# Linear attention with the tokens on the partitions: one denominator per head, the quotient turned by TensorE

## The chip, the cores and the metric

One core of a Trainium2 chip. The number compared is the device time of one execution of the whole program in microseconds: 1557.59 us before, the median of 3 runs (1555.89 to 1557.72).

## The reference, cut to what matters

Four blocks in a row, each added to x (32 sequences of 56 tokens, 256 features): a linear cross attention over a context of 32 x 1500 rows, a mixture of experts, a softmax attention over the same context, and a quantized network. The change touches only the first:

```
q = feature(layernorm(x) @ Wq.T)             # feature(t) = t + 1 if t > 0 else exp(t)
gate = sigmoid(layernorm(x) @ Wg.T + bg)
k, v = split(ctx @ Wkv.T);  k = feature(k)
summary = einsum('bhsd,bhse->bhde', k, v)    # 16 heads of 16 features
k_sum = k.sum over s
attn = (q @ summary) / (q . k_sum + 1e-6)    # one denominator for each token and head
x = x + (attn * gate) @ Wo.T
```

## The kernel before, in words

The first stage, `linear_attention`, takes the first 745 us. Two sequences make a pair: sequence h of pair p has its tokens in columns 64h to 64h+55 of a 128-column tile. Sixteen pairs are worked on, the first and the last written out, the fourteen between in a loop (`over_pairs`). A pair has 12 steps j, and each step takes 2 x 125 rows of the context (6 steps for each sequence).

Every engine runs its own instruction list and waits on semaphores. In step j, TensorE (`body` from L421) does the key matmuls of step j+2 (`keys`, L335: 12 matmuls, f32 split into high and low parts, lines L55 to L57, into ps_k), then the key sums of step j (`key_sums`, L348: 12 matmuls into ps_g or ps_t), and then at fixed steps small f32 work:

- step 0 `sums_transpose` of the odd sequence of the pair before (L375, 4 transposes), step 1 its `summary` (L383, 4 matmuls), step 2 its `attend` (L391), step 5 `project_out` (L400) of the pair before;
- step 6 `sums_transpose` of the even sequence of this pair, after a wait for `x_ready` (L444); step 7 `summary`; step 8 `norm_transpose` (L406); step 9 `queries_gates` (L412, 8 matmuls); step 11 `attend` of the even sequence.

In `attend` the summary, spread into a 128x128 tile kv that is zero off the heads' 16x16 blocks, is stationary and the 64 query columns move, for each of two halves k of the features; the same is done with ks, the key sums spread over 16 columns for each head, so that each denominator comes out 16 times. A f32 matmul leaves two records in the trace.

ScalarE makes the high parts (`context_high` L486, `feature_high` L511, `row_high` L503), the exponentials (L492, L494) and copies the sums. GpSimd makes the low parts ctx_lo of each step (`row_low`, L268) and cT_lo of the even steps (`context_low`, L276), in the order row_low(j+2) after context_low(j+3). VectorE (`body` from L680) does for each step `feature` (L612, fk), `context_low` of the odd steps (L594), `feature_low` (L618, fk_lo) and `turn_squares` (L603), and between them: `spread_summary` (L620) at steps 2 and 8, ahead of `feature`; `denominators` (L631) at step 3, `gated` (L637) at step 4, `residual` (L645) at step 6, `norm` (L652) at step 7 and `query_features` (L656) at step 10, all but the first ahead of `feature_low`.

keys(j) waits for cT_lo(j), from GpSimd for even j; key_sums(j) for fk_lo(j) and ctx_lo(j). ctx_lo(j) waits for ScalarE's `row_high`, which stands behind `feature_high` and `key_exp` in ScalarE's list, and `feature_high` waits for VectorE's fk. SyncE issues the loads; in this stage they store the transposed context and fetch it back.

Of the kernel before, what the change touches and what calls it, by code (L numbers as in the profile page):

```python
# [59 lines left out]
def linear_attention(nc, mem, dram):  # L60

    with ExitStack() as ctx:
# [43 lines left out]
        kv = sb("kv", [P, DC, P])  # L106
        ks = sb("ks", [P, DC, P])
# [5 lines left out]
        den = sb("den", [P, DC, P])  # L113
# [20 lines left out]

        def w_view(i):

            if i == 0:
                return ps_g[:, 0, :].rearrange("p (c d) -> p c d", c=DC)
            return x_view if i % 2 == 1 else ps_y[:, :].rearrange("p (c d) -> p c d", c=DC)
# [10 lines left out]
        att_done, att_step, ag_ready = sem("att_done"), sem("att_step"), sem("gated_ready")  # L150
        out_done, x_ready = sem("out_done"), sem("x1_ready")
# [170 lines left out]
        def _(pe):  # L322
# [68 lines left out]
            def attend(b, h, pairs):  # L391
                pe.wait_ge(kv_ready, b + 1)
                pe.wait_ge(q_ready, pairs)
                cols = slice(h * HALF, (h + 1) * HALF)
                for k in range(DC):
                    nc.tensor.matmul(y_view[:, k, 0, cols], kv[:, k, :], qT[:, k, cols], start=True, stop=True)
                    last = nc.tensor.matmul(y_view[:, k, 1, cols], ks[:, k, :], qT[:, k, cols], start=True, stop=True)
                last.then_inc(att_done, 1)

            def project_out(pairs):  # L400
                pe.wait_ge(ag_ready, pairs)
                for k in range(DC):
                    last = nc.tensor.matmul(ps_x[:, 0:D], ag[:, k, :], mem["woT"][:, k, :], start=k == 0, stop=k == DC - 1)
# [17 lines left out]
            def body(p, first, last):  # L421
                for j in range(JP):
# [8 lines left out]
                    if not first:  # L431
# [4 lines left out]
                        elif j == 2:  # L436
                            attend(p * 2 - 1, 1, p)
                        elif j == 5:
                            project_out(p)
                    if j == NJ:  # L440
                        if first:
                            pe.wait_ge(w_copied, 4)
                        else:
                            pe.wait_ge(x_ready, p)  # L444
# [6 lines left out]
                    elif j == NJ + 3:  # L451
                        if not first:
                            pe.wait_ge(ag_ready, p)
                        queries_gates(p)
                    elif j == NJ + 5:
                        attend(p * 2, 0, p + 1)
# [12 lines left out]
            attend(B - 1, 1, NP)  # L469
# [117 lines left out]
        def _(dve):  # L587
# [32 lines left out]
            def spread_summary(b):  # L620
                if isinstance(b, int) and b == 0:
                    dve.wait_ge(mask_steps, 4)
                dve.wait_ge(kv_done, b + 1)
                for k in range(DC):
                    nc.vector.tensor_tensor(kv[:, k, :], ps_x[:, k * P:(k + 1) * P], mem["head_mask"][:, :], ALU.mult)
                    last = nc.vector.tensor_scalar(ks[:, k, :], mem["head_mask"][:, :], gsum[:, k, D:D + 1], None, ALU.mult)
                last.then_inc(kv_ready, 1)

            ATT_STEPS = 5

            def denominators(q):  # L631
# [1422 lines left out]
```

## Time and profile before

| what | value |
|---|---|
| the profiled execution's own time | 1557.81 us |
| its span, first to last instruction | 1556.0 us |
| TensorE matmul busy, whole span | 91% |
| VectorE / ScalarE / GpSimd busy, whole span | 82% / 66% / 43% |
| in the stretch from 300 to 400 us: TensorE, VectorE, ScalarE, GpSimd busy | 95.66, 89.40, 80.56, 50.82 us |
| granted TensorE clock in that stretch | 1.00 |
| DMA engines' share in that stretch | 0.78 |
| the two reciprocals of the denominators, whole span | 15.3 and 15.0 us |
| VectorE waiting for ScalarE's fk_hi, in one turn of the pair loop | 3.5 us |

The span starts 0 at the first instruction. Busy time of TensorE is not its time at peak, since matmuls overlap; what decides is where it waits, and the start of one block to the start of the next. A wait for several semaphores is put down to the one that came last.

### The profile page before, as it was taken

The page shows a single profiled execution, that of the slowest core. Times are in us where ns is not written, and L with a number is a line of the kernel's source. Part 1 is how long each engine was busy: PE and PEld are TensorE (multiplying, and loading weights), DVE is VectorE, ACT ScalarE, POOL GpSimd, SP SyncE. Part 2 cuts the span into 40 slices and gives each one's busy share as a digit, 9 for nine tenths or more (in the row PEclk, how much of TensorE's full clock was granted, in tenths as well). Part 3 has the DMA queues.
Part 4 walks back from the last instruction along what each step waited for, and adds up shares of the span by engine and source line. Part 5 has one row for each costly group of instructions (what it writes and reads, how often), then busy time and mean ns, then how long its engine had stood idle before and what let it go on. Part 6 is the DMA issues. An engine that isn't in the chain of part 4 may idle for free. (4 is left out here: it accounts for less than half of the span.)

```text
span 1556.0 us, 35734 instructions
## 1 busy us (share of the span) xinstructions
PE 1414.9 (91%) x11191; PEld 1243.4 (80%) x11191; DVE 1275.1 (82%) x2992; ACT 1026.7 (66%) x2154; POOL 674.6 (43%) x952
## 2 busy tenths in 40 slices
PE   7899999999999999998439999999987999999994
PEld 6899999999999999998429999999974555655552
DVE  5888888888989888886879999999955677777774
ACT  5778787888787888886428777777743443544441
POOL 3355555545454554553534444444433333343321
PEclk9999999999999999999659999999998999999997
DMA  7678777777777777873255676776657477666730
GB/s 167 166 204 219 217 211 215 209 214 207 219 202 221 202 222 203 221 207 106 67 189 180 202 237 211 224 229 207 211 140 164 103 179 182 154 156 164 185 89 9
DMA packets 166517, 284.57 MB, mean 183 GB/s; under 512 B 13076, under 2 KB 122988, under 8 KB 166473
## 3 DMA queue, kind: packets, MB, share of 16 engines
q1 hardware_dynamic: 157209, 268.82, 62.1%
q0 software_dynamic: 3552, 9.70, 3.2%
q10 hardware_dynamic: 5712, 5.51, 1.0%
q8 instruction: 21, 0.34, 0.1%
q14 instruction: 23, 0.19, 0.0%
HBM read 227.36 MB, written 56.62 MB: 183 GB/s over the span
## 5 line engine op out<-in xcount | busy, mean ns | idle before, releaser
L268 POOL TENSOR_TENSOR ctx_lo<-ctx_first,ctx_hi 125x512 fp32r<-125x512 f32 x192 | 238.2, 1240 | 370.0 <-ACT ctx_hi L503 369.9
L55 PE MATMUL ps_k<-wk_hi,cT_hi 128*128 128x256 f32 x768 | 230.3, 300 | 18.2 <-POOL cT_lo L276 13.2
L618 DVE TENSOR_TENSOR fk_lo<-fk,fk_hi 125x512 fp32r<-125x512 f32 x192 | 183.7, 957 | 55.6 <-ACT fk_hi L511 52.3
L56 PE MATMUL ps_k<-wk_lo,cT_hi 128*128 128x256 f32 x768 | 215.3, 280 | 0.0
L57 PE MATMUL ps_k<-wk_hi,cT_lo 128*128 128x256 f32 x768 | 215.3, 280 | 0.0
L511 ACT ACTIVATE fk_hi<-fk 125x512 fp32r<-125x512 f32 x192 | 120.5, 628 | 120.2 <-DVE fk L612 120.2
L1158 POOL CAST wo_hi<-wo 128x256 fp32r<-128x256 f32 x231 | 109.7, 479 | 175.0 <-PE ps_h L57 175.0
L55 PEld LDWEIGHTS ps_k<-wk_hi,cT_hi 128*128 128x128 f32 x768 | 145.8, 190 | 27.8 <-issue 25.3
L1274 ACT ACTIVATE ex_h<-ps_h,bias 128x256 f32<-128x256 f32 x231 | 109.9, 476 | 74.8 <-PE ps_h L57 69.0
L1727 ACT ACTIVATE ctxT<-c_ps_t 128x500 f32<-128x500 f32 x147 | 84.2, 586 | 107.7 <-PE c_ps_t L1567 107.0
L56 PEld LDWEIGHTS ps_k<-wk_lo,cT_hi 128*128 128x128 f32 x768 | 146.0, 190 | 0.0
L57 PEld LDWEIGHTS ps_k<-wk_hi,cT_lo 128*128 128x128 f32 x768 | 146.0, 190 | 0.0
L603 DVE STREAM_TRANSPOSE squares<-ctx_first 128x256 f32<-128x256 f32 x360 | 137.1, 417 | 0.9 <-DMA ctxT<-squares 0.6
L55 PE MATMUL ps_h<-ex_xT_hi,wi_hi 128*128 128x256 f32 x462 | 131.7, 285 | 2.1 <-DVE ex_xT_lo L1297 1.4
L612 DVE SCALAR_TENSOR_TENSOR fk<-ps_k,ek 125x512 f32<-125x512 f32 x192 | 126.1, 657 | 7.6 <-ACT ek L494 7.6
L55 PE MATMUL ps_y<-wo_hi,hT_hi 128*128 128x256 f32 x462 | 131.2, 284 | 0.0
L57 PE MATMUL ps_h<-ex_xT_hi,wi_lo 128*128 128x256 f32 x462 | 130.9, 283 | 0.0
L56 PE MATMUL ps_h<-ex_xT_lo,wi_hi 128*128 128x256 f32 x462 | 130.8, 283 | 0.0
L56 PE MATMUL ps_y<-wo_lo,hT_hi 128*128 128x256 f32 x462 | 129.0, 279 | 0.0
L57 PE MATMUL ps_y<-wo_hi,hT_lo 128*128 128x256 f32 x462 | 128.7, 279 | 0.0
L1302 DVE TENSOR_TENSOR wi_lo<-wi,wi_hi 128x256 fp32r<-128x256 f32 x231 | 127.5, 555 | 0.0
L494 ACT ACTIVATE ek<-ek 125x512 f32<-125x512 f32 x192 | 121.3, 632 | 6.1
(322 smaller groups left out, 4506.1 us busy)
## 6 DMA issues: line engine op xcount, KB each, us to landing
ctxT<-squares SPq DMA_DIRECT2D x240, 192.0 KB, 3.2
cT_in<-ctxT SPq DMA_DIRECT2D x60, 768.0 KB, 4.7
ctx_first<-in_ctx SPq DMA_DIRECT2D x63, 672.0 KB
wi<-in_L_ffn_Wi SPq DMA_DIRECT2D x21, 1408.0 KB, 7.2
wo<-in_L_ffn_Wo SPq DMA_DIRECT2D x21, 1408.0 KB, 9.0
ctx_second<-in_ctx SPq DMA_DIRECT2D x24, 896.0 KB
c_ctx<-in_ctx SPq DMA_DIRECT2D x24, 896.0 KB
rows_out<-ex_y ACTq DMA_DIRECT2D x21, 256.0 KB, 7.2
```

Of the source, the lines that this page charges most:

```text
L55: nc.tensor.matmul(out, lhs[0], rhs[0], start=start, stop=False)
L56: nc.tensor.matmul(out, lhs[0], rhs[1], start=False, stop=False)
L57: return nc.tensor.matmul(out, lhs[1], rhs[0], start=False, stop=stop)
L268: nc.gpsimd.tensor_tensor(mem["ctx_lo"][:, j % 3, :, 0:D], rows(j), mem["ctx_hi"][:, j % 3, :, 0:D], ALU.subtract).then_inc(clo_done, 1)
L494: nc.scalar.activation(ek[:, j % 2], ek[:, j % 2], ACT.Exp, scale=-1.0).then_inc(e_done, 1)
L511: nc.scalar.activation(fk_hi[:, j % 2], fk[:, j % 2], ACT.Copy).then_inc(fhi_done, 1)
L603: last = nc.vector.transpose(squares[u % 2][:, :, c + i, :], ctx_in[u][:, c + i, :].rearrange("p (n s) -> p n s", s=Q))
L612: nc.vector.scalar_tensor_tensor(fk[:, j % 2], k_view(j), 0.0, ek[:, j % 2], ALU.max, ALU.add)\
L618: nc.vector.tensor_tensor(fk_lo[:, j % 2], fk[:, j % 2], fk_hi[:, j % 2], ALU.subtract).then_inc(flo_done, 1)
L1158: nc.gpsimd.tensor_copy(wo_hi[:, j, :], wo[u % 2][:, j, :]).then_inc(wo_hi_done, 1)
L1274: nc.scalar.activation(h[:, bank(par, j), :], ps_h[bank(par, j)][:, 0:UR], ACT.Gelu, bias=bias[par][:, j:j + 1])\
L1302: V.tensor_tensor(wi_lo[:, :, cols], wi[par][:, :, cols], wi_hi[:, :, cols], ALU.subtract)\
```

## The change

The tokens come to lie on the partitions. In the new `attend`, called once for each pair, the 64 query columns of each sequence are stationary, and a tile kvs[h] moves: 128 columns of spread summary with 8 more behind them, in which each head's key sums stand once. The output is 128 tokens by 136 columns for each k, of which 8 are the denominators. Each sequence of a pair has its own kvs. VectorE adds the epsilon to the 16 denominators, inverts them, and multiplies with a broadcast over 16 columns, into att; `turn_attention` transposes att back on TensorE, and `gated` multiplies with the gate. The projection goes to the second half of ps_y instead of ps_x, so `sums_transpose` no longer waits for the residual, and `queries_gates` does.

```diff
--- before.py
+++ after.py
@@ -103,14 +103,15 @@
         fk_hi, fk_lo = sb("fk_hi", [SP_, 2, 2, D], F32R), sb("fk_lo", [SP_, 2, 2, D], F32R)
         gsum = sb("gsum", [P, DC, GW])
         gsumT = sb("gsumT", [P, DC, D])
-        kv = sb("kv", [P, DC, P])
-        ks = sb("ks", [P, DC, P])
+        NH = P // HD
+        kvs = [sb(f"kvs{h}", [P, DC, P + NH]) for h in range(2)]
         xn = sb("xn", [P, D])
         xnT = sb("xnT", [P, DC, P])
         eq = sb("eq", [P, 2, DC, P])
         qT = sb("qT", [P, DC, P])
         gate = sb("gate", [P, DC, P])
-        den = sb("den", [P, DC, P])
+        den = sb("den", [P, DC, NH])
+        att = sb("att", [P, DC, P])
         ag = sb("ag", [P, DC, P])
 
         ps_t = pb("ps_t", [P, DC, 512])
@@ -131,6 +132,9 @@
         def g_view(p, h):
 
             return ps_g if h == 1 or isinstance(p, int) and p == 0 else ps_t
+
+        att_view = ps_y[:, :].rearrange("p (k d) -> p k d", k=DC)[:, :, 0:P + NH]
+        head_cols = mem["head_mask"][:, :].rearrange("p (g e) -> p g e", e=HD)[:, :, 0]
 
         def w_view(i):
 
@@ -148,6 +152,7 @@
         gT_done, gT_copied = sem("gsumT_done"), sem("gsumT_copied")
         kv_done, kv_ready = sem("kv_done"), sem("kv_ready")
         att_done, att_step, ag_ready = sem("att_done"), sem("att_step"), sem("gated_ready")
+        att_ready, attT_done = sem("att_ready"), sem("attT_done")
         out_done, x_ready = sem("out_done"), sem("x1_ready")
         xn_ready, xnT_done, xnT_copied = sem("xn_ready"), sem("xnT_done"), sem("xnT_copied")
         qg_done, qg_exp, q_step, q_ready = sem("qg_done"), sem("qg_exp"), sem("q_step"), sem("q_ready")
@@ -388,19 +393,25 @@
                                                 mem["wvT"][:, c, k * P:(k + 1) * P], start=c == 0, stop=c == DC - 1)
                 last.then_inc(kv_done, 1)
 
-            def attend(b, h, pairs):
-                pe.wait_ge(kv_ready, b + 1)
+            def attend(pairs):
+                pe.wait_ge(kv_ready, pairs * 2)
                 pe.wait_ge(q_ready, pairs)
-                cols = slice(h * HALF, (h + 1) * HALF)
                 for k in range(DC):
-                    nc.tensor.matmul(y_view[:, k, 0, cols], kv[:, k, :], qT[:, k, cols], start=True, stop=True)
-                    last = nc.tensor.matmul(y_view[:, k, 1, cols], ks[:, k, :], qT[:, k, cols], start=True, stop=True)
+                    for h in range(2):
+                        cols = slice(h * HALF, (h + 1) * HALF)
+                        last = nc.tensor.matmul(att_view[cols, k, :], qT[:, k, cols], kvs[h][:, k, :], start=True, stop=True)
                 last.then_inc(att_done, 1)
+
+            def turn_attention(pairs):
+                pe.wait_ge(att_ready, pairs)
+                for k in range(DC):
+                    last = nc.tensor.transpose(ps_y[:, k * P:(k + 1) * P], att[:, k, :], mem["ident"][:, :])
+                last.then_inc(attT_done, 1)
 
             def project_out(pairs):
                 pe.wait_ge(ag_ready, pairs)
                 for k in range(DC):
-                    last = nc.tensor.matmul(ps_x[:, 0:D], ag[:, k, :], mem["woT"][:, k, :], start=k == 0, stop=k == DC - 1)
+                    last = nc.tensor.matmul(ps_y[:, D:2 * D], ag[:, k, :], mem["woT"][:, k, :], start=k == 0, stop=k == DC - 1)
                 last.then_inc(out_done, 1)
 
             def norm_transpose(p):
@@ -434,14 +445,14 @@
                         elif j == 1:
                             summary(p * 2 - 1)
                         elif j == 2:
-                            attend(p * 2 - 1, 1, p)
-                        elif j == 5:
+                            attend(p)
+                        elif j == 4:
+                            turn_attention(p)
+                        elif j == 6:
                             project_out(p)
                     if j == NJ:
                         if first:
                             pe.wait_ge(w_copied, 4)
-                        else:
-                            pe.wait_ge(x_ready, p)
                         sums_transpose(p * 2)
                     elif j == NJ + 1:
                         summary(p * 2)
@@ -450,10 +461,8 @@
                         norm_transpose(p)
                     elif j == NJ + 3:
                         if not first:
-                            pe.wait_ge(ag_ready, p)
+                            pe.wait_ge(x_ready, p)
                         queries_gates(p)
-                    elif j == NJ + 5:
-                        attend(p * 2, 0, p + 1)
 
             pe.wait_ge(ident_ready, 1)
             transpose_context(0, 0)
@@ -466,7 +475,8 @@
             over_pairs(pe, body)
             sums_transpose(B - 1)
             summary(B - 1)
-            attend(B - 1, 1, NP)
+            attend(NP)
+            turn_attention(NP)
             project_out(NP)
 
         @block.scalar
@@ -617,34 +627,37 @@
                 dve.wait_ge(fhi_done, p * JP + j + 1)
                 nc.vector.tensor_tensor(fk_lo[:, j % 2], fk[:, j % 2], fk_hi[:, j % 2], ALU.subtract).then_inc(flo_done, 1)
 
-            def spread_summary(b):
+            def spread_summary(b, h):
                 if isinstance(b, int) and b == 0:
                     dve.wait_ge(mask_steps, 4)
                 dve.wait_ge(kv_done, b + 1)
+                to = kvs[h]
+                nc.vector.tensor_tensor(to[:, :, 0:P], ps_x[:, 0:D].rearrange("p (k d) -> p k d", k=DC),
+                                        mem["head_mask"][:, :].unsqueeze(1).to_broadcast([P, DC, P]), ALU.mult)
                 for k in range(DC):
-                    nc.vector.tensor_tensor(kv[:, k, :], ps_x[:, k * P:(k + 1) * P], mem["head_mask"][:, :], ALU.mult)
-                    last = nc.vector.tensor_scalar(ks[:, k, :], mem["head_mask"][:, :], gsum[:, k, D:D + 1], None, ALU.mult)
+                    last = nc.vector.tensor_scalar(to[:, k, P:P + NH], head_cols, gsum[:, k, D:D + 1], None, ALU.mult)
                 last.then_inc(kv_ready, 1)
 
-            ATT_STEPS = 5
-
-            def denominators(q):
-                dve.wait_ge(att_done, q * 2 + 2)
-                nc.vector.tensor_scalar(den[:, :, :], y_view[:, :, 1, :], ATT_EPS, None, ALU.add).then_inc(att_step, 1)
+            ATT_STEPS = 2
+
+            def attention(q):
+                dve.wait_ge(att_done, q + 1)
+                nc.vector.tensor_scalar(den[:, :, :], att_view[:, :, P:P + NH], ATT_EPS, None, ALU.add).then_inc(att_step, 1)
                 dve.wait_ge(att_step, q * ATT_STEPS + 1)
-                nc.vector.reciprocal(den[:, 0, :], den[:, 0, :]).then_inc(att_step, 1)
+                nc.vector.reciprocal(den[:, :, :], den[:, :, :]).then_inc(att_step, 1)
+                dve.wait_ge(att_step, q * ATT_STEPS + 2)
+                nc.vector.tensor_tensor(att[:, :, :].rearrange("p k (g e) -> p k g e", e=HD),
+                                        att_view[:, :, 0:P].rearrange("p k (g e) -> p k g e", e=HD),
+                                        den[:, :, :].unsqueeze(3).to_broadcast([P, DC, NH, HD]), ALU.mult).then_inc(att_ready, 1)
 
             def gated(q):
-                nc.vector.reciprocal(den[:, 1, :], den[:, 1, :]).then_inc(att_step, 1)
-                dve.wait_ge(att_step, q * ATT_STEPS + 3)
-                nc.vector.tensor_tensor(ag[:, :, :], y_view[:, :, 0, :], den[:, :, :], ALU.mult).then_inc(att_step, 1)
-                dve.wait_ge(att_step, q * ATT_STEPS + 4)
-                nc.vector.tensor_tensor(ag[:, :, :], ag[:, :, :], gate[:, :, :], ALU.mult).then_inc(ag_ready, 1)
-                nc.vector.engine_nop().then_inc(att_step, 1)
+                dve.wait_ge(attT_done, q + 1)
+                nc.vector.tensor_tensor(ag[:, :, :], ps_y[:, 0:D].rearrange("p (k d) -> p k d", k=DC), gate[:, :, :], ALU.mult)\
+                    .then_inc(ag_ready, 1)
 
             def residual(q):
                 dve.wait_ge(out_done, q + 1)
-                nc.vector.tensor_tensor(mem["xs"][:, q, :], ps_x[:, 0:D], mem["xs"][:, q, :], ALU.add).then_inc(x_ready, 1)
+                nc.vector.tensor_tensor(mem["xs"][:, q, :], ps_y[:, D:2 * D], mem["xs"][:, q, :], ALU.add).then_inc(x_ready, 1)
                 dve.wait_ge(x_ready, q + 1)
                 nc.vector.memset(mem["wait_slot"][:, 0:1], 0.0)
                 nc.vector.bn_stats(mem["x1_bn"][:, q, :], mem["xs"][:, q, :])
@@ -682,19 +695,19 @@
                     if first and j == NJ + 1:
                         row_scales()
                     if j == 2 and not first:
-                        spread_summary(p * 2 - 1)
+                        spread_summary(p * 2 - 1, 1)
                     elif j == NJ + 2:
-                        spread_summary(p * 2)
+                        spread_summary(p * 2, 0)
                     if not (last and j + 1 >= JP):
                         feature(p, j + 1)
                     if by_hand(p, j + AHEAD_T) or (j + AHEAD_T) % 2 and not (last and j + AHEAD_T >= JP):
                         context_low(p, j + AHEAD_T)
                     if not first:
                         if j == 3:
-                            denominators(p - 1)
-                        elif j == 4:
+                            attention(p - 1)
+                        elif j == 5:
                             gated(p - 1)
-                        elif j == NJ:
+                        elif j == NJ + 1:
                             residual(p - 1)
                     if first and j in STATS_AT:
                         row_statistics(STATS_AT[j])
@@ -728,8 +741,8 @@
             context_low(0, 2)
             feature_low(0, 0)
             over_pairs(dve, body)
-            spread_summary(B - 1)
-            denominators(NP - 1)
+            spread_summary(B - 1, 1)
+            attention(NP - 1)
             gated(NP - 1)
             residual(NP - 1)
 
```

## Rows read from the trace of the kernel before

**Rows 1.** Timeline of TensorE: start us, duration us, engine, line, operation.

```profile
287.91 0.36 PE L55 MATMUL ps_k<-wk_hi,cT_hi 128*128 128x256 f32 x1
...
301.46 0.36 PE L55 MATMUL ps_k<-wk_hi,cT_hi 128*128 128x256 f32 x1
...
304.38 0.33 PE L396 MATMUL ps_y<-qT,kv 128*128 128x64 f32 x2
...
305.19 0.36 PE L55 MATMUL ps_k<-wk_hi,cT_hi 128*128 128x256 f32 x1
...
309.11 0.39 PE L55 MATMUL ps_k<-wk_hi,cT_hi 128*128 128x256 f32 x1 [0.86 <-POOL cT_lo L276]
...
315.37 1.03 PE L403 MATMUL ps_x<-woT,ag 128*128 128x256 f32 x4
316.20 0.38 PE L55 MATMUL ps_k<-wk_hi,cT_hi 128*128 128x256 f32 x1
...
332.01 0.36 PE L55 MATMUL ps_k<-wk_hi,cT_hi 128*128 128x256 f32 x1
```

**Rows 2.** Waits in one turn, 298.3 to 342.4: us in total, times, longest.

```profile
PE ps_k L55 <- POOL cT_lo L276: 0.9, 1, 0.9
...
PE ps_x L379 <- DVE xs L647: 0.4, 1, 0.4
...
PE ps_k L55 <- DVE cT_lo L594: 0.3, 1, 0.3
PE ps_t L55 <- DVE fk_lo L618: 0.2, 1, 0.2
```

**Rows 3.** Timeline of GpSimd, 299 to 317.

```profile
299.81 1.29 POOL L276 TENSOR_TENSOR cT_lo<-cT_in,cT_hi 128x512 fp32r<-128x512 f32 x1
301.86 1.20 POOL L268 TENSOR_TENSOR ctx_lo<-ctx_first,ctx_hi 125x512 fp32r<-125x512 f32 x1 [0.76 <-ACT ctx_hi L503]
306.54 1.21 POOL L268 TENSOR_TENSOR ctx_lo<-ctx_first,ctx_hi 125x512 fp32r<-125x512 f32 x1 [3.49 <-ACT ctx_hi L503]
307.70 1.28 POOL L276 TENSOR_TENSOR cT_lo<-cT_in,cT_hi 128x512 fp32r<-128x512 f32 x1
...
313.20 1.63 POOL L268 TENSOR_TENSOR ctx_lo<-ctx_first,ctx_hi 125x512 fp32r<-125x512 f32 x1 [2.62 <-ACT ctx_hi L503]
314.79 1.28 POOL L276 TENSOR_TENSOR cT_lo<-cT_in,cT_hi 128x512 fp32r<-128x512 f32 x1
```

**Rows 4.** Timeline of VectorE, 300 to 314.

```profile
300.14 1.52 DVE L618 TENSOR_TENSOR fk_lo<-fk,fk_hi 125x512 fp32r<-125x512 f32 x1 [1.07 <-ACT fk_hi L511]
...
302.44 0.69 DVE L626 TENSOR_SCALAR ks<-head_mask,gsum 128x128 f32<-128x128 f32 x1
...
303.45 0.68 DVE L612 SCALAR_TENSOR_TENSOR fk<-ps_k,ek 125x512 f32<-125x512 f32 x1
...
308.01 1.51 DVE L618 TENSOR_TENSOR fk_lo<-fk,fk_hi 125x512 fp32r<-125x512 f32 x1
...
313.09 0.69 DVE L618 TENSOR_TENSOR fk_lo<-fk,fk_hi 125x512 fp32r<-125x512 f32 x1
```

**Rows 5.** Timeline of ScalarE, one line.

```profile
304.16 0.63 ACT L511 ACTIVATE fk_hi<-fk 125x512 fp32r<-125x512 f32 x1 [1.87 <-DVE fk L612]
```

**Rows 6.** Timeline of TensorE in the third stage, matmuls with 64 stationary columns.

```profile
1262.08 1.95 PE L1610 MATMUL c_ps_r<-c_ctx,probsT 125*64 125x256 f32 x16
...
1265.13 1.08 PE L1610 MATMUL c_ps_r<-c_ctx,probsT 125*64 125x256 f32 x8
```

**Rows 7.** Groups of VectorE's instructions by form: count, busy us, mean ns.

```profile
L635 DVE RECIPROCAL den<-den 128x128 f32<-128x128 f32 x16 | 15.3, 953 | 0.6
...
L934 DVE RECIPROCAL r_rstd<-r_var_eps 128x16 f32<-128x16 f32 x1 | 0.3, 253 | 0.1
```

**Rows 8.** Timeline of TensorE at the end of the stage.

```profile
737.16 0.62 PE L396 MATMUL ps_y<-qT,kv 128*128 128x64 f32 x2 [0.97 <-DVE ks L626]
...
742.29 2.08 PE L403 MATMUL ps_x<-woT,ag 128*128 128x256 f32 x4 [3.24 <-DVE ag L642]
```

## The prediction

> **What bounds the kernel now.** I read the busy time by stretch first (table of the profile), then the waits of one turn of the pair loop, then the timelines of the four engines in that turn, then the end of the stage. The change touches only the linear attention, the first 745 us. A turn (one pair of batches, 12 steps j) lasts 332.01 - 287.91 = 44.10 us [rows 1]; I write keys(j) for the key matmuls of step j, which TensorE issues two steps ahead.
>
> TensorE is busy nearly throughout, but it is not alone in setting the pace: in a turn it stands still 0.9 us for cT_lo of GpSimd, 0.4 us for the residual sum before `sums_transpose`, 0.3 us for cT_lo of VectorE and 0.2 us for fk_lo, 1.8 us in all [rows 2]. The reader should then see how narrow the other places are. cT_lo of even steps comes from GpSimd: for keys(4) it ends at 299.81 + 1.29 = 301.10, TensorE starts at 301.46 [rows 1, 3]; for keys(6) at 308.98, TensorE starts at 309.11 after waiting; for keys(8) at 314.79 + 1.28 = 316.07, TensorE starts at 316.20. So a chain of ScalarE, VectorE and GpSimd runs through the whole first half of the turn 0.1 to 0.4 us ahead of TensorE. Work taken from TensorE there gives at most that much; the rest has to come from the chain.
>
> The chain from keys(4) to keys(6), read backwards: cT_lo at 307.70, ctx_lo at 306.54 [rows 3], behind ScalarE's ctx_hi, ek and fk_hi from 304.16, which waited 1.87 us for fk [rows 5]; fk at 303.45, behind the spreading of the summary (four instructions; the first ks at 302.44 took 0.69 us), behind fk_lo at 300.14, which took 1.52 instead of 0.69 us [rows 4]. GpSimd's cT_lo ran from 299.81 to 301.10, and fk_lo ended 0.56 us after it: the two engines did not work side by side. The same shows for ks: GpSimd ran from 301.86 to 303.06 [rows 3], ks ended at 303.13.
>
> **The change, part by part.**
>
> *Attention matmuls.* Before, two calls of `attend` (steps 2 and 11), each 305.19 - 304.38 = 0.81 us [rows 1]. After, one call at step 2: four matmuls with 64 stationary columns, in two halves of the columns, and 136 moving columns. The nearest rows are the readouts of the third stage, 64 stationary and 256 moving columns: x16 records 1.95 us, x8 records 1.08 us [rows 6], so 0.87 us for 8 records and 0.21 us fixed. At 136 columns I scale 0.87 by 136/256 to 0.46, plus 0.21: 0.67 us. Ends: 0.46 (nothing fixed) and 1.08 (the 256-column block as it is). I take 0.7. The Trainium skill, TensorEngine Tiling (Array Packing), Key Properties, says that a change of tiling mode drains TensorE, which speaks against this change. By that rule the block costs its fixed part at both ends, 0.9 us at worst as an estimate; without it 0.5.
>
> *Turning the quotient.* Two 128x128 transposes in step 4, a quarter of `summary`'s record count; 4 records of project_out with 256 columns take 0.83 us [rows 1], so 2 shorter ones lie between 0.1 and 0.4 us; I take 0.25. They wait for att, which VectorE finishes in step 3, over 3 us earlier: no wait. TensorE's work falls by 1.62 - 0.7 - 0.25 = 0.7 us a turn.
>
> *Spreading the summary*, twice a turn. Four instructions become one 128x256 product out of PSUM and two of 8 columns. The first I put at 0.4 us: fk, also out of PSUM, takes 0.68 for 512 columns [rows 4], and a start is paid in any case. The small ones are bounded below by almost nothing and above by the wait for GpSimd. Seen from the row, ks ended 0.07 us after GpSimd's ctx_lo, and this was a wait and not its own work; the small ones would start at 302.7, GpSimd is busy until 303.06, so the group ends at about 303.25, with 0.1 us for each of the two, instead of 303.45: 0.2 us. If they do not wait, it ends at about 302.9: 0.5 us. I take 0.2, since the operation is the same one. The Trainium skill, Advanced Engine Details and Errata, VectorE Performance Modes, says that an SBUF-to-SBUF instruction with even dimensions takes two read ports, and that such instructions and GpSimd's block each other; 8 columns are even. By that rule it is 0.2, by the arithmetic of the element count 0.5.
>
> *Denominators.* Before: one sum of 256 columns, two reciprocals of 128 columns at 0.95 us each, two products of 256 [rows 7], at 0.4 us for each 256 columns 3.1 us. After: a sum and a reciprocal of 16 columns (the latter 0.25 us [rows 7]), and two products, 1.3 us at most. VectorE is not the bound on the whole; what counts is where the time sat. `gated` in step 4 (a reciprocal and two products, 1.8 us) pushed fk_lo(5) to 313.09 [rows 4]; GpSimd's ctx_lo for keys(8), started 313.20, then took 1.63 instead of 1.21 us [rows 3], and TensorE waited 0.2 us for fk_lo. In step 5, where the one product left goes, feature_low waits for ScalarE's fk_hi in any case, which covers its 0.4 us; without that cover it would cost the 0.4. Gained on the chain: 0.4 us.
>
> *Moves.* `project_out` from step 5 to 6, the residual from 6 to 7, TensorE's wait for the residual from `sums_transpose` (step 6) to `queries_gates` (step 9), by when it has been met for long: 0.4 us of waiting goes. Behind the residual in VectorE's queue stand norm, fk_lo(8) and cT_lo(11); the residual's 0.8 us (a 256-column sum and the statistics, 0.4 us each by the same scale) only changes places with work of step 7. While VectorE does these, TensorE has two steps, a summary and six transposes to do before keys(11), and this is what covers them; if the projection came late, each 0.1 us of lateness would stand in front of fk_lo(8). Queues of SP and GpSimd are not passed; no DMA is touched.
>
> **The sum, by segments of the turn.** From the keys after the queries (287.91) to keys(4): TensorE took 13.55 us; without the attention of step 11 it would take 12.7, but the chain delivers cT_lo at 301.10, 13.2 us on: gain 0.3. From keys(4) to keys(8): 14.74 us before; the chain gives 0.2 (spread) and 0.4 (fk_lo no longer in the way), TensorE could do it in under 13: gain 0.6, and 0.1 more or less by who of VectorE and GpSimd goes first. From keys(8) to the next turn's 332.01: 15.81 us before; the waits for the residual and for cT_lo go (0.7), the projection is now in this part (316.20 - 315.37 = 0.83) but a switch between kinds of matmul is saved: gain 0.0. Together 0.95 us of 44.10; 15 turns carry it: 14.3 us.
>
> At the end of the stage nothing covers anything. From the last attention's first matmul to the projection are 742.29 - 737.16 = 5.1 us [rows 8]; both reciprocals (1.9) shrink to 0.25, a matmul group falls out, a transpose with its handing over (about 0.7) comes in: 1.5 us less (ends 0.5 and 2.5), and the attention of step 11 stands open there, 0.8. Together 2.3. Sum: 16.6 us. The profiled execution took 1557.81 us, the median of the runs is 1557.59, so the two bases are one: **1541 us**. The ends of a turn: 0.55 us if the 0.4 us of fk_lo closes up again, 1.6 us if the small spreads do not wait (0.3 more at each of steps 2 and 8). With them 1531 to 1547.
>
> A measurement of this kernel can tell about 0.2%, 3.1 us, from no change.
>
> **Rivals.**
> - *TensorE alone sets the pace* once VectorE is relieved: all 1.8 us of waits go and the 0.7 us of work come out, 2.5 us a turn, 38 + 2 us: 1518 to 1522 us. For it: VectorE loses over 3 us a turn. Against: GpSimd's cT_lo is never more than 0.4 us early in the first half, and its chain is mostly ScalarE's. Chance 0.12.
> - *Nothing reaches the end of the turn*: small spreads wait for GpSimd as ks did, fk_lo meets GpSimd elsewhere, and the gaps close up as new waits at keys(4) and keys(8). Only the end of the stage gains: 1555 us. This is also the case that the change doesn't do what it says to the path. Chance 0.10.
> - *Slower, by a meeting of VectorE and GpSimd in step 3*: the shorter attention ends near 307.6, when GpSimd's ctx_lo (306.54) ends at 307.75 and its cT_lo(6) is about to start. If fk_lo(4), which stood behind cT_lo before (308.01, 1.51 us [rows 4]), goes ahead of it, the chain's most urgent member is held by fk_lo's 0.6 to 0.7 us. It decides against the change only from over 0.95 us a turn, so where it also happens at another even step: 2 x 0.7 - 0.95 = 0.45 us a turn, 7 us, less the 2.3: 1562 us. For it: the moments differ by 0.1 us. Against: fk and fk_hi come earlier in exchange, which shortens the next segment. Chance 0.06.
> - The forecast: 0.72.
>
> The range takes in the forecast's ends and the second rival, and reaches part of the way to the first: 1525 to 1556. Left out are the slower case and most of the first rival. Faster by over 0.2% 0.84 (forecast and first rival), within 0.2% 0.10, slower 0.06.
>
> **What would show it.** Right: a turn of 43.0 to 43.4 us; no wait of TensorE on xs; a new or longer wait at keys(4) or keys(8) for GpSimd's cT_lo; the attention block near 0.7 us; 8-column spreads with a minimum near 0.1 us and some near 0.5 to 1 us where GpSimd is busy; fk_lo(5) over 1 us earlier against keys(7). Wrong: a turn under 42.5 us (the chain was no bound), or over 43.9 (the gain is lost on it); or the attention block over 1.1 us; or TensorE waiting for att or ag inside the loop.

## The result and the profile after

The changed kernel takes 1547.61 us, the median of 6 runs (1546.61 to 1550.45), against 1557.65 us (6 runs, 1555.89 to 1562.88). The ratio is 0.993, with a 95% interval of 0.9912 to 0.9948: 10 us less, where 16.6 us less, 1541 us, had been forecast. The span of the profiled execution went from 1556.0 to 1544.9 us.

| what | before | after |
|---|---|---|
| mean turn of the pair loop | 44.17 us | 43.67 us |
| from the last queries to the last statistics of the stage | 17.4 us | 13.7 us |
| from there to the end of the span | 811.1 us | 812.0 us |

The mean turn is a fifteenth of the time from the first queries (64.9 and 64.1 us) to the last (727.5 and 719.2); the last start that the view gives is that of the group's last record, 0.8 us in, which makes all means 0.05 us too long alike. So 15 turns gave 7.5 us and the end of the stage 3.7; the first queries came 0.8 earlier, and what follows took 0.9 longer: 11.1 us between the two spans.

The waits of one turn of the changed kernel, 316.7 to 360.3 (us in total, times, longest), beside [rows 2]:

```profile
PE ps_k L55 <- POOL cT_lo L281: 2.1, 3, 1.0
DVE cT_lo L604 <- ACT cT_hi L496: 2.0, 3, 0.9
DVE squares L613 <- DMA ctxT<-squares: 1.1, 2, 0.7
ACT gsumT L532 <- PE ps_x L384: 1.0, 1, 1.0
```

TensorE in this turn no longer waits for the residual, nor for VectorE's cT_lo or fk_lo. (In some other turns it waits for fk, 5.2 us in five waits from 100 to 690 us.) But its wait for GpSimd's cT_lo grew from 0.9 to 2.1 us, so that it stands still 2.1 us a turn where it stood 1.8. TensorE, timeline, beside [rows 1]:

```profile
328.13 0.36 PE L55 MATMUL ps_k<-wk_hi,cT_hi 128*128 128x256 f32 x1
...
334.68 0.38 PE L55 MATMUL ps_k<-wk_hi,cT_hi 128*128 128x256 f32 x1 [0.62 <-POOL cT_lo L281]
...
341.67 0.36 PE L55 MATMUL ps_k<-wk_hi,cT_hi 128*128 128x256 f32 x1
...
344.68 0.68 PE L402 MATMUL ps_y<-kvs,qT 128*64 128x136 f32 x8
345.30 0.39 PE L55 MATMUL ps_k<-wk_hi,cT_hi 128*128 128x256 f32 x1
...
349.46 0.38 PE L55 MATMUL ps_k<-wk_hi,cT_hi 128*128 128x256 f32 x1 [1.04 <-POOL cT_lo L281]
...
356.06 0.38 PE L55 MATMUL ps_k<-wk_hi,cT_hi 128*128 128x256 f32 x1 [0.41 <-POOL cT_lo L281]
...
358.98 1.03 PE L414 MATMUL ps_y<-woT,ag 128*128 128x256 f32 x4
...
371.66 0.36 PE L55 MATMUL ps_k<-wk_hi,cT_hi 128*128 128x256 f32 x1
```

The waits are at keys(2) of the next pair, keys(6) and keys(8). By the segments of the prediction: from the keys after the queries to keys(4) 341.67 - 328.13 = 13.54 us (13.55 before), from keys(4) to keys(8) 14.39 (14.74), from there to 371.66 15.60 (15.81). The middle one falls into two unlike halves: from keys(4) to keys(6) 7.79 us, where it was 309.11 - 301.46 = 7.65 before, and from keys(6) to keys(8) 6.60, where it was 7.09 [rows 1]. The attention block is 0.62 us long, 344.68 to 345.30.

What happens ahead of keys(6) and keys(8) is seen on the other two engines. GpSimd, beside [rows 3]:

```profile
346.47 1.20 POOL L273 TENSOR_TENSOR ctx_lo<-ctx_first,ctx_hi 125x512 fp32r<-125x512 f32 x1 [3.17 <-ACT ctx_hi L513]
347.62 1.72 POOL L281 TENSOR_TENSOR cT_lo<-cT_in,cT_hi 128x512 fp32r<-128x512 f32 x1
...
353.04 1.20 POOL L273 TENSOR_TENSOR ctx_lo<-ctx_first,ctx_hi 125x512 fp32r<-125x512 f32 x1 [2.55 <-ACT ctx_hi L513]
354.19 1.75 POOL L281 TENSOR_TENSOR cT_lo<-cT_in,cT_hi 128x512 fp32r<-128x512 f32 x1
```

VectorE, beside [rows 4]:

```profile
342.51 0.38 DVE L635 TENSOR_TENSOR kvs<-ps_x,head_mask 128x256 f32<-128x256 f32 x1
342.81 0.64 DVE L638 TENSOR_SCALAR kvs<-head_mask,gsum 128x8 f32<-128x8 f32 x2
343.38 0.68 DVE L622 SCALAR_TENSOR_TENSOR fk<-ps_k,ek 125x512 f32<-125x512 f32 x1
...
346.63 0.16 DVE L645 TENSOR_SCALAR den<-ps_y 128x16 f32<-128x16 f32 x1
346.82 0.25 DVE L647 RECIPROCAL den<-den 128x16 f32<-128x16 f32 x1
347.11 0.42 DVE L649 TENSOR_TENSOR att<-ps_y,den 128x256 f32<-128x256 f32 x1
347.46 0.74 DVE L628 TENSOR_TENSOR fk_lo<-fk,fk_hi 125x512 fp32r<-125x512 f32 x1
...
354.03 0.75 DVE L628 TENSOR_TENSOR fk_lo<-fk,fk_hi 125x512 fp32r<-125x512 f32 x1 [0.54 <-ACT fk_hi L521]
```

fk_lo stands at 347.46, 0.16 us ahead of cT_lo(6), and again at 354.03, 0.16 us ahead of cT_lo(8). Both times cT_lo, 1.28 us long before the change, takes longer, 1.72 and 1.75 us, and ends 1.14 and 1.16 us after fk_lo has ended: most of its work had to wait until fk_lo was through. This is the meeting that the third rival named, at two even steps. The kernel is faster all the same.

At the end of the stage, TensorE's timeline of the changed kernel:

```profile
728.63 0.68 PE L402 MATMUL ps_y<-kvs,qT 128*64 128x136 f32 x8 [0.79 <-DVE kvs L638]
730.34 0.44 PE L408 MATMUL ps_y<-ident,att 128*128 128x128 f32 x2 [1.03 <-DVE att L649]
731.29 1.13 PE L414 MATMUL ps_y<-woT,ag 128*128 128x256 f32 x4 [0.52 <-DVE ag L655]
```

From the attention to the projection 731.29 - 728.63 = 2.66 us, against 5.1 [rows 8]. And the projection itself takes 1.13 us where it took 2.08 [rows 8]. The windows show the difference in the clock (length, TensorE, its weight loads, VectorE, ScalarE, GpSimd busy, then granted clock, DMA share, GB/s). Before:

```profile
737.00:742.00 5.00, 1.90 (x8) 1.71 (x8) 2.90 (x6) 0.00 (x0) 0.00 (x0) 0.53 0.00 0
742.00:746.00 4.00, 2.08 (x4) 1.18 (x4) 1.48 (x10) 0.43 (x1) 0.00 (x0) 0.50 0.00 0
```

After:

```profile
718.00:733.00 15.00, 9.57 (x71) 7.79 (x70) 5.13 (x16) 3.77 (x8) 1.18 (x1) 0.99 0.01 2
733.00:737.00 4.00, 0.00 (x0) 0.00 (x0) 3.07 (x28) 1.80 (x4) 0.00 (x0) 0.50 0.36 80
```

Before, the clock was at 1.00 until 737.0 and had fallen to its lower level of 1.2 GHz, 0.50, from 737.5 on: behind the 0.97 us in which TensorE had waited for the spread summary [rows 8], and before the long wait for the denominators, through which it stayed down. After, it was still at 2.4 GHz (1.00 in each window from 728 to 732.5) until the projection was done, through waits of 0.79, 1.03 and 0.52 us. That is not so in every kernel with the new attention. In ten of the twelve profiled ones the last projection took 1.13 to 1.18 us; in f4 below it took 1.88, and in f1 2.08, after the same waits:

```profile
720.77 2.08 PE L414 MATMUL ps_y<-woT,ag 128*128 128x256 f32 x4 [0.52 <-DVE ag L655]
```

The granted clock was 0.50 there from 720.77 to 723. So the 0.95 us of the projection is in part luck: when the clock falls, these waits alone do not decide, and what does stays open.

### The profile page after: what moved, and what is told of

The parts are those of the page before. It is cut to its first block and busy times, and to the rows that moved or that the text cites. A ratio compares the mean times of both kernels' runs of the same rounds, so it can differ in the third digit from the quotient of the medians.

```text
span 1544.9 us, 35435 instructions
## 1 busy us (share of the span) xinstructions
PE 1400.2 (91%) x11095; PEld 1228.2 (80%) x11095; DVE 1227.1 (79%) x2944; ACT 1030.0 (67%) x2154; POOL 679.7 (44%) x952
## 5 line engine op out<-in xcount | busy, mean ns | idle before, releaser
L273 POOL TENSOR_TENSOR ctx_lo<-ctx_first,ctx_hi 125x512 fp32r<-125x512 f32 x192 | 230.3, 1200 | 345.4 <-ACT ctx_hi L513 345.3
L281 POOL TENSOR_TENSOR cT_lo<-cT_in,cT_hi 128x512 fp32r<-128x512 f32 x90 | 126.4, 1404 | 13.5 <-ACT cT_hi L496 13.5
```

The lines of the kernel that those rows point to most:

```text
L273: nc.gpsimd.tensor_tensor(mem["ctx_lo"][:, j % 3, :, 0:D], rows(j), mem["ctx_hi"][:, j % 3, :, 0:D], ALU.subtract).then_inc(clo_done, 1)
L281: nc.gpsimd.tensor_tensor(squared(cT_lo, j), turned_rows(j), squared(cT_hi, j), ALU.subtract).then_inc(lo_done[0], 1)
```

## The experiments

All are compared by the mean turn of one profiled execution, and by the time beside runs of the kernel before on the same chip (medians 1557.4 us for e1, e2, e3 and e4c; 1558.8 for e4, e5, e6 and e8; 1558.02 for f1 to f4). Where no interval is given the time is that of a single run, and six runs of the changed kernel lie 3.8 us apart; the turn is steadier: three edits that left the loop's pace alone gave 43.63 to 43.67 us. All start from the changed kernel but for e8_before_low_6_8.

**The attention of step 11, put back as idle work.**

```diff
                         queries_gates(p)
+                    elif j == NJ + 5:
+                        idle_attend(p)
```

> The changed kernel with four idle f32 matmuls of 64 columns put back at step 11, as the first attend call had them (0.81 us of TensorE and about 0.08 of switching a turn; results unused). Mean turn of the changed kernel 43.67 us. Theory (GpSimd's cT_lo sets the time of keys(2) of the next turn, where TensorE waits 0.62 us): the work fills that wait, the turn grows by 0.2 to 0.3 us, the total by 3 to 5 us. Rival (TensorE's own work sets the pace): the turn grows by 0.9 us, the total by 13 us.

Turn 43.63 us, 1546.88 us. The work costs nothing at all, even less than the theory gave it: keys(2) start 334.26 - 327.68 = 6.58 us after the keys behind the queries, where it was 6.55 without the work. The wait for GpSimd's cT_lo is gone and nothing else has moved. So nothing of the 0.3 us was gained in this segment. The trace of before already had the sign of it, at the same step:

```profile
293.03 1.28 POOL L276 TENSOR_TENSOR cT_lo<-cT_in,cT_hi 128x512 fp32r<-128x512 f32 x1
294.49 0.36 PE L55 MATMUL ps_k<-wk_hi,cT_hi 128*128 128x256 f32 x1
```

cT_lo(2) ended at 294.31, 0.18 us ahead of keys(2); where TensorE waits for cT_lo it starts 0.13 us after its end (308.98 and 309.11 [rows 1, 3]). Only 0.05 us was free.

**Four buffers for the squares.**

```diff
-        squares = [sb(f"squares{i}", ...) for i in range(2)]
+        squares = [sb(f"squares{i}", ...) for i in range(4)]
...
-                    dve.wait_ge(stored, p * 256 + u * 64 - 320)
+                    dve.wait_ge(stored, p * 256 + u * 64 - (384 if u == 3 else 448))
```

> The changed kernel with four buffers for the transposed squares in place of two, so that VectorE doesn't wait for the store two units back. Rival theory (the missing gain went into VectorE's new waits for the stores, 19.8 us in 13.5 turns against 0.4 before): the turn falls from 43.67 to about 43.2 or less, the total by 7 us or more. Theory (GpSimd's chain): the waits for the stores go, TensorE's waits for fk (1.0 us in every second or third turn) go with them, but the turn falls by no more than 0.2 us, 3 us in total.

Turn 43.66 us, 1546.39 us. The rival is out: the missing gain is not in these waits. But the theory's detail was wrong too: VectorE's waits in 100 to 680 us hardly fell (16.4 us, against 19.8 in 100 to 690), so it was for the most part not the store of the squares that they waited for, although the profile names it. TensorE's waits for fk fell from 5.2 to 0.9 us, and the turn did not move. The instruction also waits for the loads of the context; that these end the wait was not shown.

**cT_lo of steps 6 and 8 on VectorE.**

```diff
-  if (j + AHEAD_T) % 2 == 0 and not (last ...                                    # GpSimd
+  if (j + AHEAD_T) % 2 == 0 and (j + AHEAD_T) % JP not in (6, 8) and not (last ...
-  if by_hand(...) or (j + AHEAD_T) % 2 and not (last ...                          # VectorE
+  if by_hand(...) or ((j + AHEAD_T) % 2 or (j + AHEAD_T) % JP in (6, 8)) and not (last ...
```

> The changed kernel with cT_lo of steps 6 and 8 computed by VectorE in place of GpSimd (0.7 us each on VectorE, 1.3 to 1.75 on GpSimd). Theory (the chain over GpSimd's ctx_lo and cT_lo, lengthened by meetings with VectorE's fk_lo, sets the time of keys(6) and keys(8)): TensorE's waits of 1.04 and 0.41 us there shrink to under 0.3 together, the turn falls by 0.7 to 1.2 us to 42.5 to 43.0, the total by 10 to 18 us. Rival (ScalarE's and VectorE's lists set the pace, GpSimd is only the last link): the turn stays within 0.2 us of 43.67 or grows, since VectorE gets 1.4 us more.

Turn 42.77 us, 1533.96 us (4 runs, 1528.77 to 1535.68), ratio to the kernel before 0.9845 (0.9821 to 0.9868). The turn is where the theory had it. The wait at keys(6) is gone; at keys(8) 0.49 us is left, more than the 0.3 expected, now for VectorE; TensorE's waits that are left, in 100 to 680 us:

```profile
PE ps_k L55 <- POOL cT_lo L281: 8.6, 14, 0.6
PE ps_k L55 <- DVE cT_lo L604: 6.4, 14, 0.5
```

The first is keys(2), 0.62 us each time, the second keys(8). This is also the shortest turn of the study.

**fk_lo of step 4 a little later.**

```diff
+                nc.vector.reciprocal(spare[:, 0, 0:32], gate[:, 0, 0:32])
                 dve.wait_ge(att_step, q * ATT_STEPS + 2)
```

> The changed kernel with one more small reciprocal (32 columns, about 0.35 us, unused) in VectorE's attention at step 3, so that fk_lo of step 4 comes to its turn after GpSimd's cT_lo(6) has begun. Theory (the meeting of fk_lo and cT_lo(6) costs 0.44 us of the path): cT_lo(6) takes 1.28 again in place of 1.72 us, the wait at keys(6) falls to about 0.6, the turn by 0.3 to 0.4 us. Rival (exchange: fk_lo early shortens what follows): keys(6) comes earlier, keys(8) does not, the turn stays within 0.15 us.

Turn 43.67 us, 1548.70 us. Inconclusive: the added instruction (0.29 us) fell into time in which VectorE waited for its own reciprocal. fk_lo came 1.43 us after the start of fk, 1.41 without it; it still stood 0.15 us ahead of cT_lo (348.98 and 349.13), and cT_lo still took 1.72 us. The two were not parted.

**The reciprocals put back.**

```diff
+                nc.vector.reciprocal(spare[:, 0, :], gate[:, 0, :])      # in attention, step 3
...
+                        elif j == 4:
+                            nc.vector.reciprocal(spare[:, 1, :], gate[:, 1, :])
```

> The changed kernel with the two 128-column reciprocals of before put back on VectorE (0.95 us each, unused results), one at step 3 inside attention, one at step 4. Mean turn of the changed kernel 43.67, of the kernel before 44.17 us. Theory (the long gated at step 4 delayed fk_lo(5), and with it GpSimd's ctx_lo in front of keys(8)): the turn grows by 0.3 to 0.5 us, most of what the change gained. Rival (VectorE has slack there): under 0.1 us.

Turn 43.25 us, 1540.80 us: 1.8 us more work on VectorE (0.89 and 0.94) and 0.42 us less in a turn. Neither theory allowed for that. VectorE at step 3:

```profile
345.48 0.89 DVE L649 RECIPROCAL spare<-gate 128x128 f32<-128x128 f32 x1
346.29 0.36 DVE L651 TENSOR_TENSOR att<-ps_y,den 128x256 f32<-128x256 f32 x1
346.57 1.37 DVE L629 TENSOR_TENSOR fk_lo<-fk,fk_hi 125x512 fp32r<-125x512 f32 x1
```

and GpSimd:

```profile
346.11 1.29 POOL L282 TENSOR_TENSOR cT_lo<-cT_in,cT_hi 128x512 fp32r<-128x512 f32 x1
...
352.78 1.27 POOL L282 TENSOR_TENSOR cT_lo<-cT_in,cT_hi 128x512 fp32r<-128x512 f32 x1
```

fk_lo now stands behind cT_lo and waits for it (1.37 us), and both cT_lo take 1.3 us again. TensorE waits 0.59 us at keys(6) in place of 1.04. From keys(4) to keys(8) it is 354.18 - 340.18 = 14.00 us, 0.39 less than in the changed kernel, which is nearly the whole difference of the turn. All of it comes between keys(4) and keys(6): 347.53 - 340.18 = 7.35 us in place of 7.79, just the 0.44 us by which the meeting had lengthened cT_lo(6). Between keys(6) and keys(8) it takes 6.65 us, 6.60 in the changed kernel, though cT_lo(8) is shorter too: what the second meeting costs is not shown here.

**The moves undone.**

```diff
-                        elif j == 6:
+                        elif j == 5:
                             project_out(p)
...
+                            pe.wait_ge(x_ready, p)          # ahead of sums_transpose, not of queries_gates
...
-                        elif j == NJ + 1:
+                        elif j == NJ:
                             residual(p - 1)
```

> The changed kernel with the projection back at step 5, the residual at step 6 and TensorE's wait for it in front of the transposes of step 6. Theory (the moves are worth their wait): the wait for the residual comes back with 0.3 to 0.5 us, the projection pushes keys(8) back by 0.8 us where TensorE waited 0.41 us for GpSimd; the turn grows by 0.3 to 0.9 us. Rival (the chain covers both): within 0.1 us of 43.67.

Turn 42.97 us, 1537.96 us: against theory and rival, 0.70 us less. TensorE at keys(6) and keys(8):

```profile
345.71 0.38 PE L55 MATMUL ps_k<-wk_hi,cT_hi 128*128 128x256 f32 x1 [1.02 <-POOL cT_lo L281]
...
352.39 0.47 PE L55 MATMUL ps_k<-wk_hi,cT_hi 128*128 128x256 f32 x1
```

keys(8) come 6.68 us after keys(6), hardly later than in the changed kernel (6.60), though the projection stands between them; behind them it is missing, and the way to keys(10) takes 7.12 us in place of 7.89. The wait for the residual does not come back: the residual is ready in time. That the short denominators are the reason is argued, not tested.

**The projection behind the transposes.** The last result allows two readings: the projection's place, or the delay of the transposes, for which ScalarE waits 1.0 us in the changed kernel.

```diff
-                        elif j == 6:
-                            project_out(p)
...
                         sums_transpose(p * 2)
+                        if not first:
+                            project_out(p)
```

> The changed kernel with the projection still at step 6 but behind the four transposes of the summary instead of ahead of them. Theory (the place counts: at step 6 nothing of TensorE's waiting covers the projection): ScalarE's wait of 0.95 us for the transposes goes, the turn stays within 0.1 us of 43.67. Rival (the projection delayed the transposes, and with them ScalarE's copy and cT_hi behind it, and that was the loss): the turn falls by 0.4 to 0.7 us, as it did with the moves undone.

Turn 43.71 us, 1549.96 us. ScalarE's wait is gone and the turn has not moved (VectorE now waits 0.6 us a turn for the summary, which it did not before). With the lengths of the two stretches above, this speaks for the place: at step 5 the projection fills time in which TensorE would wait for GpSimd.

**The spread put back.**

```diff
-                nc.vector.tensor_tensor(to[:, :, 0:P], ...)
                 for k in range(DC):
-                    last = nc.vector.tensor_scalar(to[:, k, P:P + NH], head_cols, ...)
+                    nc.vector.tensor_tensor(to[:, k, 0:P], ...)
+                    last = nc.vector.tensor_scalar(to[:, k, P:2 * P], mem["head_mask"][:, :], ...)
...
```

> The changed kernel with the four 128-column instructions of before for the spreading of the summary (the denominators then come from the first head's columns alone, so the output is not the reference's). Theory (the spread stands in the chain to keys(6), and its small instructions wait for GpSimd just as the large ones did): the turn grows by about 0.2 us. Rival (the spread is off the path by now): 0.0. Second rival (it is worth its full 0.5 us twice): 0.5 us or more.

Turn 43.90 us, 1551.32 us: 0.23 us a turn, as the theory had it. Its denominators come from the first head alone, as said above, so only its time can be used.

**The same move of cT_lo in the kernel before.**

> The kernel before, unchanged but for cT_lo of steps 6 and 8, which VectorE computes in place of GpSimd. In the changed kernel the same edit took the turn from 43.67 to 42.77 us (0.90). Theory (the change's relief of VectorE is what makes room for it): here the gain is smaller, 0.2 to 0.6 us from 44.17, 3 to 9 us in total. Rival (the two edits are independent): 0.9 us, a turn of 43.3, 13 us in total. Second rival (VectorE was full): no gain or a loss.

Turn 45.47 us, 1577.99 us, ratio 1.0128 (1.011 to 1.0145): a loss of 1.3 us a turn, the second rival. VectorE's list had no room at these steps; now TensorE waits for fk_lo (100 to 680 us):

```profile
PE ps_t L55 <- DVE fk_lo L618: 19.8, 24, 1.0
```

The one edit is worth +1.3 us a turn without the change and -0.9 us with it. That the relief of VectorE is the part of the change that makes the room is read from this wait; the changed kernel with both the long reciprocals and this edit was not run.

**Both cures together**, the projection at step 5 and cT_lo of steps 6 and 8 on VectorE, and then step 2 as well.

> The changed kernel with the projection and residual at their old steps 5 and 6 (turn 42.97 us alone) and cT_lo of steps 6 and 8 on VectorE (turn 42.77 alone; 43.67 with neither). Theory (two separate losses: the projection stands where TensorE never waits instead of where it waits for GpSimd, and GpSimd's chain to keys(6) and keys(8)): the gains mostly add, a turn of 42.0 to 42.3 us, 1522 to 1527 us. Rival (both edits heal the same wait at keys(8)): 42.6 to 42.8 us.

> As f1, with cT_lo of step 2 on VectorE too, where TensorE still waits 0.62 us for GpSimd. Theory (GpSimd's chain there as well): 0.4 to 0.6 us less than f1, a turn of 41.5 to 41.8, near the 41.4 us of TensorE's work. Rival (VectorE's list is full there, as in the kernel before with cT_lo(6) and (8)): no gain or a loss against f1.

Turns 42.93 and 42.95 us; 1537.27 us (ratio 0.9861, 0.9839 to 0.9883) and 1537.79 us (0.9869, 0.9849 to 0.9889). The gains do not add; even the rival's 42.6 was too low. Both turns are some 0.16 us longer than that of e3_low_6_8; in the times that is not clear of noise, as the intervals overlap. TensorE of the first, 0.74 us of waiting that neither part had:

```profile
351.72 1.13 PE L414 MATMUL ps_y<-woT,ag 128*128 128x256 f32 x4 [0.74 <-DVE ag L655]
```

VectorE of the first:

```profile
350.05 1.28 DVE L604 TENSOR_TENSOR cT_lo<-cT_in,cT_hi 128x512 fp32r<-128x512 f32 x1 [0.24 <-ACT cT_hi L496]
351.26 0.41 DVE L655 TENSOR_TENSOR ag<-ps_y,gate 128x256 f32<-128x256 f32 x1
```

With GpSimd's wait at keys(6) gone TensorE is at step 5 earlier, and now ag, behind cT_lo(8) in VectorE's list, is late for a projection at step 5. In the second kernel the wait at keys(2) is gone as foretold, and nothing comes of it: the wait for ag is as long (9.6 us, 13 times).

**The squares ahead of fk_lo**, on top of the moves undone.

```diff
+                    if j in (3, 5):
+                        squares_of()
                     if not (last and j + 1 >= JP):
                         feature_low(p, j + 1)
+                    if j not in (3, 5):
+                        squares_of()
```

> The changed kernel with the projection and residual at their old steps (42.97 us a turn), and at steps 3 and 5 VectorE transposes its squares ahead of fk_lo, so that fk_lo stands 0.7 us later and GpSimd's cT_lo(6) and cT_lo(8) have begun. No work is added or taken away. Theory (fk_lo taking its turn just before cT_lo costs 0.44 and 0.47 us on the chain): both cT_lo take 1.28 again in place of 1.71 and 1.74 us, the turn falls by 0.3 to 0.5 to about 42.55. Rival (what made the kernel with the reciprocals put back faster was something else): within 0.1 us of 42.97.

Turn 43.71 us, 1548.85 us, ratio 0.9938 (0.9917 to 0.9959): 0.74 us more than without the swap. At step 3 it did what was meant: cT_lo(6) takes 1.28 us, the wait at keys(6) is 0.59 us, and from keys(4) to keys(6) it takes 350.20 - 342.86 = 7.34 us, where it took 7.77 with the moves undone and no swap. But the wait for the squares' data, 18.1 us in all, falls on this step, and fk_lo(4) now stands behind it:

```profile
350.18 0.77 DVE L613 STREAM_TRANSPOSE squares<-ctx_first 128x256 f32<-128x256 f32 x2 [1.47 <-DMA ctxT<-squares]
350.87 1.23 DVE L628 TENSOR_TENSOR fk_lo<-fk,fk_hi 125x512 fp32r<-125x512 f32 x1
```

TensorE waits for it (5.0 us, 13 times) behind keys(6). At step 5 the meeting stayed: fk_lo and cT_lo(8) both start at 356.27, and cT_lo(8) takes 1.79 us. From keys(6) to keys(8) it takes 7.99 us, against 6.68. The meeting at step 3 and its 0.4 us are confirmed a second time; the order is no cure.

## Why the prediction came out as it did

*The frame was right.* A chain over ScalarE, VectorE and GpSimd's cT_lo runs beside TensorE's work and decides the first two segments. e3_low_6_8 takes the last link away and gains 0.90 us a turn. The first rival, TensorE alone, is out: with 0.8 us of its work back (e1) the turn did not grow.

*Step 11*: forecast 0.3 us, measured 0.01. Its removal was put against the time when cT_lo(4) is ready, but the chain already binds one even step earlier, at keys(2), where only 0.05 us was free: the wait of 0.62 us took the place of the work. The slack was read at keys(4), and not at each even step.

*The attention block*: taken 0.7 us, measured 0.62 to the next start, so no more than the 0.46 us of its columns and the fixed 0.2 us that the readouts had shown. By the rule of the Trainium skill (TensorEngine Tiling (Array Packing), Key Properties) that a mode change drains the engine I had 0.9 at worst as an estimate; a cost of a drain by itself does not show in this trace. Turning the quotient was taken at 0.25 us and took 0.14 (352.41 to 352.55).

*The spread*: taken 0.2 us, measured 0.23 (e6). The small instructions did wait: two of 8 columns took 0.64 us from 342.81, and ended 0.15 us after GpSimd's ctx_lo (342.08, 1.22 us); at the end of the stage, with GpSimd idle, the same two took 0.36 us. The 0.1 us put on each was too low, the shortest takes 0.22. That two-port instructions and GpSimd block each other (the Trainium skill, Advanced Engine Details and Errata, VectorE Performance Modes) agrees with this trace.

*The denominators*: forecast 0.4 us from fk_lo(5) no longer standing in front of ctx_lo. That happened: ctx_lo at 353.04 takes 1.20 us in place of 1.63 [rows 3], and from keys(6) to keys(8) the changed kernel is 0.49 us shorter, 0.41 with the projection at its old place (e5). That it is this and nothing else which gives the 0.41 us is argued, not isolated by a run. But at both steps 3 and 5 the shorter work put fk_lo just ahead of cT_lo, which made cT_lo 0.44 and 0.47 us longer. The third rival had named this meeting, with 0.7 us at each of two steps and a chance of 0.06. It happened at both, and 0.44 us of it is shown as time, at step 3 (e4, f3): from keys(4) to keys(6) the spread gave about 0.3 us, the meeting took 0.44, and the stretch came out 0.14 us longer than before. Of the 0.6 us forecast from keys(4) to keys(8) 0.35 was left. The kernel did not get slower: the rival's mechanism was right, and its price was too high.

*The moves*: this is the step that failed worst. The prediction counted the wait for the residual as a gain of 0.4 us that the moves bring, and set the projection's new place against it, 0.0 for the last segment (measured 0.2). Undone, the moves save 0.70 us a turn (e5): the wait for the residual goes without them, and the projection left a place where 0.8 us of TensorE's work cost 0.1 for one where it costs 0.8. The prediction's own segments said so: between keys(4) and keys(8) the chain was still to take 14.74 - 0.6 = 14.1 us where TensorE needed under 13, and a move out of there into a part that TensorE sets costs its full length.

*The end of the stage*: forecast 2.3 us, measured 3.7. From the attention to the start of the projection 1.5 was forecast and 5.13 - 2.66 = 2.5 measured, and the 0.8 us of the attention of step 11 came to 0.2. The other 1.0 lies behind the start of the projection. The sum went by durations at the lower clock; that the clock would stay at its upper level was not in it, and the projection alone shows 0.95 us of that. Two other kernels with the same waits did not get it all (f1, f4).

In sum 15 x 0.95 + 2.3 were forecast and 15 x 0.50 + 3.7 measured. The segments as the prediction gives them (0.3, 0.6 and 0.0) add up to 0.9 and not 0.95, which is 0.8 us of its 16.6. The turn came out at 43.67 us, longer than the 43.0 to 43.4 that it gave as the sign of being right, and the end of the stage, partly by luck with the clock, hid 1.4 us of what the turns fell short.

## What to carry to other kernels

Before you move a piece of work in a list, ask of both places who sets the time there: the same 0.8 us cost 0.1 us where the engine waits anyway and 0.8 us where it does not. Work saved on an engine that is not the bound is first of all room; here it paid when the last link of the chain was moved into it, and the same move cost time in the kernel without that room. And when VectorE's instructions get shorter, look at what each then meets on GpSimd: reciprocals that nobody needs made this kernel faster, by putting one instruction behind another.

## What the runs showed of the hardware that was not expected

VectorE's fk_lo (two inputs in SBUF) and GpSimd's cT_lo exclude each other for the whole of an instruction, in the order of arrival. How little decides was not expected: a start 0.16 us apart made cT_lo 1.72 us long in place of 1.28, and in the other order fk_lo 1.37 us in place of 0.74. This agrees with the rule of the Trainium skill (SBUF — State Buffer, Who interferes with whom) that a VectorE instruction with two inputs in SBUF contends with a GpSimd instruction that reads SBUF, and that the order of issue, not the shape, decides who blocks.

The moment at which TensorE's clock falls can differ between executions with the same waits. At the end of the stage the changed kernel had it at 1.00 through waits of 0.79, 1.03 and 0.52 us and the projection after them (1.13 us); f1 had the same waits, and its clock fell to 0.50 just before the projection (2.08 us).
